# A projection in the order channels, then halves, with 2,048-byte runs of q, k and v in DRAM, and six of 32 PSUM copies on VectorE

**Profile.** The page is one execution under the profiler, slowest core; times in us unless marked ns, Lnnn a source line. Parts: engine busy times, 40 slices in busy tenths (PEclk is TensorE's granted clock), DMA queues, the critical chain, the costliest instruction groups (busy, mean ns, idle before and its releaser), DMA issues. The chain is left out here.

```text
span 14313.4 us, 230556 instructions
## 1 busy us (share of the span) xinstructions
PE 13110.7 (92%) x75776; PEld 10999.4 (77%) x75776; DVE 11895.8 (83%) x14129; ACT 8996.5 (63%) x11182; POOL 4830.0 (34%) x3792
## 2 busy tenths in 40 slices
PE   6888977777777789999999999969999999999999
PEld 5888866566555667777777777749999999999999
DVE  4444478898888978888888888879999999999999
ACT  5888854454444557777777777745555555555555
POOL 1111111111111146666666666633333333333332
PEclk9999999999999999999999999989999999999999
DMA  6999976666656655555555555544444444444443
GB/s 155 239 238 237 241 241 221 235 208 221 238 202 223 224 149 146 135 134 144 145 138 134 142 146 140 134 122 112 125 128 127 125 124 117 127 126 125 128 127 88
DMA packets 2103362, 2329.41 MB, mean 163 GB/s; under 512 B 212737, under 2 KB 1991745, under 8 KB 2044225
## 3 DMA queue, kind: packets, MB, share of 16 engines
q1 hardware_dynamic: 1860354, 1839.83, 43.8%
q0 software_dynamic: 242688, 486.86, 15.9%
HBM read 1507.09 MB, written 817.40 MB: 162 GB/s over the span
## 5 line engine op out<-in xcount | busy, mean ns | idle before, releaser
L77 PE MATMUL e_ps<-e_xh,e_th 128*128 128x480 f32 (+7 forms) x8640 | 2946.2, 341 | 68.4 <-DVE e_xl L1413 68.3
L79 PE MATMUL e_ps<-e_xh,e_tl 128*128 128x480 f32 (+7 forms) x8640 | 2954.9, 342 | 0.0
L78 PE MATMUL e_ps<-e_xl,e_th 128*128 128x480 f32 (+7 forms) x8640 | 2947.8, 341 | 0.0
L77 PE MATMUL b_ps<-b_xh,b_th 128*128 128x512 f32 (+1 forms) x3456 | 1424.6, 412 | 707.5 <-DVE b_xl L647 707.5
L1060 DVE TENSOR_REDUCE c_nmax<-c_ps_s 128x2 f32<-128x512 f32 x2048 | 1407.8, 687 | 759.2 <-PE c_ps_s L915 707.4
L1020 ACT ACTIVATE c_prob<-c_ps_s,c_nmax 128x256 f32<-128x256 f32 x4096 | 1717.1, 472 | 406.8 <-DVE c_nmax L1060 378.8
L77 PEld LDWEIGHTS e_ps<-e_xh,e_th 128*128 128x128 f32 x8640 | 1621.4, 188 | 154.3 <-DVE e_xl L1413 70.1
L1351 POOL TENSOR_TENSOR e_g<-e_t 128x3777 f32<-128x3777 f32 x192 | 1244.9, 6484 | 1433.1 <-DVE e_xl L1413 1404.1
L78 PEld LDWEIGHTS e_ps<-e_xl,e_th 128*128 128x128 f32 x8640 | 1623.7, 188 | 86.9
L79 PEld LDWEIGHTS e_ps<-e_xh,e_tl 128*128 128x128 f32 x8640 | 1622.0, 188 | 80.4
L1383 ACT ACTIVATE e_th<-e_g 128x1920 fp32r<-128x1920 f32 x384 | 1579.5, 4113 | 5.7 <-PE e_ps L79 2.1
(11 more groups left out here) (148 smaller groups left out, 29003.4 us busy)
## 6 DMA issues: line engine op xcount, KB each, us to landing
e_t<-kpad POOLq DMA_DIRECT2D x384, 944.8 KB, 10.5
b_t<-in_w POOLq DMA_DIRECT2D x576, 192.0 KB, 12.8
q<-a_tok SPq DMA_DIRECT2D x64, 1536.0 KB, 17.8
k<-a_tok SPq DMA_DIRECT2D x128, 768.0 KB, 12.5
v<-a_tok SPq DMA_DIRECT2D x64, 1536.0 KB, 15.7
b_raw_v<-v SPq DMA_DIRECT2D x24, 4096.0 KB, 27.2
b_raw_q<-q SPq DMA_DIRECT2D x24, 4096.0 KB, 17.3
b_raw_k<-k SPq DMA_DIRECT2D x24, 4096.0 KB, 29.3
```

The costliest lines, as they stand in the source:

```text
L77: pe.matmul(out, w_hi, x_hi, start=start, stop=False)
L78: pe.matmul(out, w_hi, x_lo, start=False, stop=False)
L79: return pe.matmul(out, w_lo, x_hi, start=False, stop=stop)
```

**Starting point.**

- median of 3 runs: 14,324.24 us (14,321.1 to 14,330.78)
- profiled execution, its own time: 14,315.08 us
- span of the profile: 14,313.4 us
- mean granted TensorE clock: 0.982
- busy: PE, DVE, ACT, POOL: 13,110.7 (92%), 11,895.8 (83%), 8,996.5 (63%), 4,830.0 us (34%)
- DMA: 2,103,362 packets, 2,329.41 MB, 1,991,745 packets under 2 KB
- stretch with work on a_ps (projection): up to about 1,850 us

**Reference program.**

```python
# --- layer 0 (conv_preact) ---
x = x + _L0_conv_ref(_gn(x), ...)
# --- layer 1 (conv_preact) ---
x = x + _L1_conv_ref(_gn(x), ...)

def _L0_conv_ref(x, w_qk, b_qk, w_q5, b_q5, w_k5, b_k5, w_v, b_v, w_cape, b_cape):
    qk = conv2d(x, w_qk, b_qk, pad=0)
    q, k = jnp.split(qk, 2, axis=1)
    v = conv2d(x, w_v, b_v, pad=0)
    cape = conv2d(v, w_cape, b_cape, pad=2, groups=DIM)
    q = im2cswin(conv2d(q, w_q5, b_q5, pad=2, groups=DIM) + cape)
    k = im2cswin(conv2d(k, w_k5, b_k5, pad=2, groups=DIM) + cape)
    vw = im2cswin(v)
    q = q * SCALE
    attn = jax.nn.softmax(jnp.einsum('whqd,whkd->whqk', q, k), axis=-1)
    out = jnp.einsum('whqk,whkd->whqd', attn, vw)
    ...
    return windows2img(out, H_SP, W_SP, H, W) + cape
```

**Patch.** The loop over channel halves is outside and the loop over width halves inside. `a_tok` becomes two tiles, one for each half of the channels, each with both halves of the width; q, k and v in DRAM hold two groups of eight channels side by side for each image, so that a run of a store is 2,048 bytes. An image leaves in four transfers at two points, where it was eight at four points. Products 11, 12, 13, 28, 29 and 30 of each image's 32 are copied by VectorE, the others by ScalarE; the counter of free PSUM slots becomes one for each slot, and two of the splits move to other products. The depthwise stage loads q, k and v with 32 runs of 1,024 bytes on each partition, and the attention stage loads v in two transfers instead of one, in runs of 512 bytes as before.

```diff
+    uses = lambda k, s: sum(slot(j) == s for j in range(k))
+    EACH = [uses(4 * PAIRS, s) for s in range(SLOTS)]
+    BY_DVE = (11, 12, 13, 28, 29, 30)
...
-        tok = [[sb(f"a_tok{h}{c}", [P, NC, WH]) for c in range(2)] for h in range(2)]
+        tok = [sb(f"a_tok{c}", [P, NC // (2 * C8), 2, 2, C8 * WH]) for c in range(2)]
...
+        def place(k):
+            c, h, n = k // (2 * PAIRS), k // PAIRS % 2, k % PAIRS
+            return view(tok[c][:, :, :, :, :].rearrange("p g e h n -> p (g e h n)"), h * C8 * WH + 2 * n,
+                        [[1, 2], [2 * C8 * WH, NC // C8], [WH, C8]])
+
+        def product(k):
+            return ps[:, slot(k), :, 0:NC].rearrange("p b (g c) -> p b g c", c=C8)
...
-                for h in range(2):
-                    for c in range(2):
-                        u = 2 * h + c
-                        sp.wait_ge(prod_free, i * 32 + (PAIRS * (u + 1) + SLOTS))
+                for c in range(2):
+
+                    for s in range(SLOTS):
+                        sp.wait_ge(prod_free[s], i * EACH[s] + (uses(2 * PAIRS * (c + 1), s) + 1))
                         sp.sem_inc(passed, 1)
-                        out = [(0, 0, CHANNELS), (1, 0, NC - CHANNELS)] if c == 0 else \
-                            [(1, NC - CHANNELS, CHANNELS), (2, 0, CHANNELS)]
-                        o = 0
-                        for s, c0, c1 in out:
-                            dst = qkv[s][c0 // C8:c1 // C8, :, bass.ds(i, 1), h, :].rearrange("g p o n -> p (g o) n")
-                            piece = tok[h][c][:, o:o + c1 - c0, :].rearrange("p (g c) w -> p g (c w)", c=C8)
-                            sp.dma_start(dst, piece).then_inc(stored[u], 16)
-                            o += c1 - c0
+                    out = [(0, 0, CHANNELS), (1, 0, NC - CHANNELS)] if c == 0 else \
+                        [(1, NC - CHANNELS, CHANNELS), (2, 0, CHANNELS)]
+                    o = 0
+                    for s, c0, c1 in out:
+                        g0, g1 = c0 // (2 * C8), c1 // (2 * C8)
+                        dst = qkv[s][g0:g1, :, bass.ds(i, 1), :, :, :].rearrange("g p o e h n -> p (g o) (e h n)")
+                        piece = tok[c][:, o:o + g1 - g0, :, :, :].rearrange("p g e h n -> p g (e h n)")
+                        sp.dma_start(dst, piece).then_inc(stored[c], 16)
+                        o += g1 - g0
...
+            def take(i, k):
+
+                dve.wait_ge(prod, i * 32 + (k + 33))
+                dve.wait_ge(stored[k // (2 * PAIRS)], i * 32 + 32)
+                dve.tensor_copy(place(k), product(k)).then_inc(prod_free[slot(k)], 1)
...
+                if not first:
+                    for k in BY_DVE[:3]:
+                        take(i - 1, k)
...
+            def late(i):
+                for k in BY_DVE[3:]:
+                    take(i, k)
+
+            statistics(0, 0, 0, True)
             split(0, 0, 0)
             with dve.Fori(0, IMAGES // 2 - 1) as m:
                 i = m * 2
                 split(i, 0, 1)
                 statistics(m, 1, i + 1)
                 split(i + 1, 1, 0)
+                late(i)
                 split(i + 1, 1, 1)
                 statistics(m + 1, 0, i + 2)
                 split(i + 2, 0, 0)
+                late(i + 1)
...
-                act.wait_ge(prod, i * 32 + 16 * (h + 1))
+                act.wait_ge(prod, i * 32 + (3 + h) * PAIRS)
...
-                u, n = k // PAIRS, k % PAIRS
-                if n == 0:
-                    act.wait_ge(stored[u], i * 32 + 32)
+                c = k // (2 * PAIRS)
+                if k % (2 * PAIRS) == 0:
+                    act.wait_ge(stored[c], i * 32 + 32)
                 act.wait_ge(prod, i * 32 + (k + 33))
-                dst = view(tok[u // 2][u % 2][:, :, :].rearrange("p a b -> p (a b)"), 2 * n, [[1, 2], [WH, NC]])
-                act.activation(dst, ps[:, slot(k), :, 0:NC], ACT.Copy).then_inc(prod_free, 1)
+                act.activation(place(k), product(k), ACT.Copy).then_inc(prod_free[slot(k)], 1)
             def image(i, par, last):
                 for k in range(4 * PAIRS):
-                    take(i, k)
+                    if k not in BY_DVE:
+                        take(i, k)
+                    if k == 0:
+                        split_rest(i, par, 1)
                     if k == 1:
-                        split_rest(i, par, 1)
-                    if k == 3:
                         split_first(i, par, 1)
                     if not last and k == 2 * PAIRS + 2:
                         root(i + 1)
-                    if not last and k == 2 * PAIRS + 6:
+                    if not last and k == 3 * PAIRS - 1:
                         split_rest(i + 1, 1 - par, 0)
                     if not last and k == 3 * PAIRS:
                         split_first(i + 1, 1 - par, 0)
...
-                for h in range(2):
-                    pe.wait_ge(lo, i * 4 + 2 * (h + 1))
-                    pe.wait_ge(copied, i * 2 + (h + 1))
-                    for c in range(2):
+                for c in range(2):
+                    for h in range(2):
+                        if c == 0:
+                            pe.wait_ge(lo, i * 4 + 2 * (h + 1))
+                            pe.wait_ge(copied, i * 2 + (h + 1))
                         for n in range(PAIRS):
-                            k = (2 * h + c) * PAIRS + n
+                            k = (2 * c + h) * PAIRS + n
                             if not last and k == 2 * PAIRS - 2:
                                 group_sums(i + 1, 0)
                             if not last and k == 2 * PAIRS + 1:
                                 group_sums(i + 1, 1)
-                            pe.wait_ge(prod_free, i * 32 + (k + 2 if k < 2 else k + 1))
+                            pe.wait_ge(prod_free[slot(k)], i * EACH[slot(k)] + (uses(k, slot(k)) + 1))
...
-            def load(n, g):
-                sp.dma_start(raw[n][:, :], rows(scratch_in[n], g)).then_inc(landed[n], 16)
+            def load(n, g, e):
+
+                src = scratch_in[n][bass.ds(g, 1), :, :, e, :, :].rearrange("o p b h n -> (o p) b (h n)")
+                sp.dma_start(raw[n][:, :].rearrange("p (b n) -> p b n", b=IMAGES), src).then_inc(landed[n], 16)
...
-                    load("q", g + 1)
+                    load("q", m + i, 1 - i)
...
-                    sp.dma_start(tile(rv[h][:, :]), rows(qkv[2], i, h)).then_inc(v_landed[h], 16)
+                    for e in range(2):
+                        src = qkv[2][:, :, bass.ds(i, 1), e, h, :].rearrange("g p o n -> p (g o) n")
+                        sp.dma_start(pairs(rv[h])[:, :, e, :], src).then_inc(v_landed[h], 16)
...
-    qkv = [scratch(n, [CG, P, IMAGES, 2, C8 * WH]) for n in ("q", "k", "v")]
+    qkv = [scratch(n, [CG // 2, P, IMAGES, 2, 2, C8 * WH]) for n in ("q", "k", "v")]
```

More of the change, by code:

```diff
@@ L258, in project_phase @@
         sums = lambda o: ps_sums[:, o:o + 1]
-        w_src = tok[1][1][:, 0:3 * QKV // WH, :].rearrange("p a b -> p (a b)")
+        w_src = tok[1][:, :, :, :, :].rearrange("p g e h n -> p (g e h n)")
         src = [w_src[:, n * QKV:(n + 1) * QKV] for n in range(3)]
@@ L263, in project_phase @@
         x_landed = [sem(f"a_x_landed{i}") for i in range(2)]
-        stored = [sem(f"a_stored{i}") for i in range(4)]
-        steps, summed, rooted, normed, hi, copied, lo, prod, prod_free, bn, passed = (sem("a_" + n) for n in (
-            "steps", "summed", "rooted", "normed", "hi", "copied", "lo", "prod", "prod_free", "bn", "passed"))
+        stored = [sem(f"a_stored{i}") for i in range(2)]
+        steps, summed, rooted, normed, hi, copied, lo, prod, bn, passed = (sem("a_" + n) for n in (
+            "steps", "summed", "rooted", "normed", "hi", "copied", "lo", "prod", "bn", "passed"))
+        prod_free = [sem(f"a_prod_free{i}") for i in range(SLOTS)]
         block = ctx.enter_context(nc.Block())
+        def place(k):
[4 more added lines that the diff above has]
+            return ps[:, slot(k), :, 0:NC].rearrange("p b (g c) -> p b g c", c=C8)
         @block.sync
@@ L309, in _ @@
                 image(IMAGES - 2 + par, par, False)
-            for u in range(4):
-                sp.wait_ge(stored[u], 32 * (IMAGES + 1))
+            for c in range(2):
+                sp.wait_ge(stored[c], 32 * (IMAGES + 1))
         @block.gpsimd
         def _(pool):
-            for u in range(4):
-                pool.sem_inc(stored[u], 32)
+            for c in range(2):
+                pool.sem_inc(stored[c], 32)
             for h in range(2):
@@ L330, in _, with statistics @@
             dve.tensor_tensor(w_rest_lo[:, :], src[2][0:BIAS_HI + 1, :], w_rest_lo[:, :].bitcast(F32), ALU.subtract).then_inc(w_split, 1)
-            def statistics(m, par, i):
+            def take(i, k):
+                dve.wait_ge(prod, i * 32 + (k + 33))
+                dve.wait_ge(stored[k // (2 * PAIRS)], i * 32 + 32)
+                dve.tensor_copy(place(k), product(k)).then_inc(prod_free[slot(k)], 1)
```

(29 more changed lines are left out.)

**Forecast.** The prediction took DMA to bound the projection at 52.9 us an image before, TensorE at 46.0 us after: 6.9 us times 32 saves 221 us, other stages zero. 14,324 less 221 is 14,103, given as 14,100 us, between 14,010 and 14,190.

**Effect.** Faster: a run takes 1.7% less time than it did.

The changed kernel takes 14,074.24 us (median of 4 runs, 14,068.47 to 14,078.26), beside 14,322.67 us for the kernel before on the same chip: a ratio of 0.9828, 95% interval 0.9811 to 0.9845. Its profiled execution has a span of 14,066.7 us.

A forecast was written before the change was run, and what follows sets the result against it.

The forecast's parts named there:

- The DMA engines set the projection's pace: Projection before the change: DMA busy share 1.08 at 238 GB/s, 12.6 MB and 52.9 us an image.
- 2,048-byte runs are what frees them: Projection stores: 2,048-byte runs instead of 512 give 333 GB/s, 37.8 us an image, so transfers leave the path.
- TensorE then sets 46.0 us an image, 221 us saved: Projection: 43.1 us of matmuls plus 2.9 us an image; 6.9 us saved times 32 images, 221 us.
- mask products and stalls: Projection: 2.9 us an image for sixteen mask products and short stalls at the splits and VectorE's six copies.
- The start: Projection before the change: 52.9 us an image, from 32 ScalarE copies of 1.653 us each.
- The depthwise stage changes by zero: Depthwise stage: 1,024-byte loads put at zero; ScalarE's waits for small matrices may move tens of us either way.
- the old run as 16 KB: Depthwise loads of q, k and v before the change: taken as one run of 16 KB per partition.
- Copies on VectorE take TensorE's waits away: Projection: ScalarE keeps 26 copies and four splits, 38.8 us an image; VectorE has room for six, about 1.2 us each.
- The strongest way to lose: Projection stays at 52.9 us, depthwise loads cost 362 us more transfer, a quarter shows: 14,415 us; chance of slower 0.04.

The follow-up runs named there:

- the cut: Kernel before with each projection store split in two, even and odd groups of channels, addresses as before: 14,197.5 us, ratio 0.9814.

**Why the time was forecast nearly right, and the steps behind it were not.**

**What the 248 us are, stated by themselves.** Two things, both of the layout of q, k and v in DRAM. About 160 us come in the depthwise stage, from loads that now run over 1,024 bytes a piece instead of 32 KB, so that the small matrices `b_t` on the other DMA queue no longer land late: with such loads alone in the kernel before, it took 14,161.0 instead of 14,315.3 us, and with the long runs put back into the changed kernel it took 14,255.6 us. About 111 us come in the projection, from DRAM addresses that its stores step through: with only the distances padded in the kernel before, by one image, the projection took 1,540 instead of 1,667 us (the latter in the trace of another set of runs) and the kernel 14,197.5 us. Some 24 us go off again: 12 of them are a longer gap between the two stages and 9 a longer attention stage, but kernels of either layout show that stage at 4,370 or at 4,380 us, so these 9 are not read as an effect. The order of channels and halves and the six copies on VectorE gained nothing and rather cost: with both, but the old layout, the kernel took 14,374.5 us beside 14,311.7 us before, and in the new layout with 512-byte stores 14,090.0 us, where the old order with all copies on ScalarE took 14,039.3 us (in another set, the kernel before within 4 us of its time in the first). The copies alone made no difference (14,073.3 beside 14,074.2 us), so what costs is the order or the moments that moved with it; which of them is open.

**The DMA engines set the projection's pace: right.** Their share of 1.08 fell to 0.88, ScalarE's waits for stores, 103 us in 1,000, went away, and an image took 48.6 instead of 52.1 us.

**2,048-byte runs are what frees them: wrong.** I took the 333 GB/s of a stretch with long runs against the 238 GB/s of the projection as the price of 512 bytes. With the changed order and layout and 512-byte runs the kernel took 14,090.0 us, 16 us from the changed kernel, and the old order with 512-byte runs in the new layout took 14,039.3 us (ratio 0.9808, 0.9792 to 0.9824, beside 0.9828, 0.9811 to 0.9845, of the changed kernel). The plainest case is the kernel before with padding alone, its 512-byte runs and its transfers kept: the projection took 1,540 us. So long runs are not needed; whether they would have been enough at the old distances was not tried. In the mean over the queue, of which 98% are 512-byte stores, a packet took 48.2 ns where a transfer steps through groups 4,096 KB apart with partitions 32 KB apart; with 4,224 KB and 33 KB, or with every other group in a transfer of its own, it took 36.8 ns. That the memory serves addresses at such distances badly when they are in flight together fits all the kernels run here, but that is an inference; no record shows the memory itself. The Trainium skill, page "DMA: Bandwidth & Descriptors", section "Latency and other measured facts", has that copies slow down where rows in DRAM stand a large power of two apart, and that a few KiB of padding restore the rate. The padded run agrees with the cure (one more KB between partitions, 128 KB between groups). It is not simply the power of two that decides here: 64 KB and 8,192 KB, the changed layout, are fast, though all kernels that have them also use 2,048-byte runs or stores cut in more pieces.

**TensorE then sets 46.0 us an image, 221 us saved: right engine, wrong size.** The measured figures are 1,555.3 / 32 = 48.6 us and 111 us. From 500 to 1,500 us the changed kernel makes 6,576 matmuls of the products, 20.55 images, and TensorE is busy 938.9 us, 913.0 of them with these matmuls. So an image has 44.4 us of them where I had 43.1, counted from 25 that followed each other without a break; right behind a wait the timeline shows one at 0.40 instead of 0.29 us, and the rest of the 1.3 us is not taken apart. For mask products and stalls I had allowed 2.9 us together. They are 4.3 us: 1.3 us for the mask products, the rest of TensorE's busy time, and 3.0 us of waits for ScalarE's copies (63 waits, 61.1 us in 1,000), behind the two pairs of splits. No wait ahead of the mask products falls into this stretch. The start was off as well: 52.9 us, read from the middle of the stage, is 1,666.7 / 32 = 52.1 us over all of it. The two errors, 2.6 and 0.8 us, times 32 are 109 of the 110 us that are missing.

**The depthwise stage changes by zero: wrong, by 160 us, the larger part of the gain.** The row that showed it was read: ScalarE's wait for the small matrices, of which I said that it might move by tens of us either way. Its size was not taken: over 2,700 us of that stage it is 285.5 us in 21 waits, one of 13.6 us in the mean in each group of channels. With loads in one long run a `b_t` transfer took up to 43.5 us to land, more than the ring of eight tiles covers (ScalarE waited 14.5 us in the group where the longest took 42.4 us); with 1,024-byte runs it took at most 20.5 us and the wait was gone, while the loads themselves took longer (k: 29.3 us before, 41.1 us after, in the median). Of the 160 us, 121 are idle time of TensorE and 38 the same matmuls at a higher clock: behind each stall some ran at a granted clock of 0.50. I also had the old run as 16 KB; a load is 4,096 KB over 128 partitions, so it was 32 KB.

**Copies on VectorE take TensorE's waits away: no effect.** All 32 on ScalarE gave 14,073.3 us beside 14,074.2 us. ScalarE was then busy 881 of 1,000 us in the projection, against 758 with six of the copies on VectorE, and kept up.

So 14,100 us was close by luck: 110 us too much in one stage, 160 us too little in another and 24 us lost elsewhere nearly cancelled. The sum was not right. The strongest way to lose (long transfers in 1,024-byte runs cost the depthwise stage 90 us) had the cost right in kind and the sign of its effect wrong.

**What to carry to other kernels.**

A DMA share of one says that the engines are held, not why: before paying for longer runs, change only the distance in DRAM between what one transfer and its neighbours touch. Here one unused image of padding in the kernel before gives the projection all that the change gave it and a little more (1,540 against 1,555 us). When small transfers that the critical engine needs share DMA engines with long-run transfers, look at the longest time to landing, not the median, and try shorter runs for the large ones; and count a stall of TensorE with the slow matmuls behind it. Padding with the old order and 1,024-byte loads together was not tried.

**What the runs showed of the hardware that was not expected.**

- The packets of the projection, 98% of them 512-byte stores, took 48.2 or 36.8 ns in the mean, by their DRAM addresses alone (padding) or by how the same addresses were dealt out to transfers (the cut).
- Loads at a higher DMA cost made a stage faster: share 0.66 to 0.81, stage 3,217 to 3,058 us.
- The longest landing of a 192 KB transfer on the other queue went from 43.5 to 20.5 us when its neighbours' runs went from 32 KB to 1 KB. With the long runs alone put back it was 48.7 us.
- The kernel before took 14,312 to 14,323 us in three sets of runs and 14,468.2 us (14,446.76 to 14,498.52) in the fourth, while the cut and the padded kernel in that set took 14,197.5 us with a projection of 1,540 us, as the old order in the new layout had in another set. No profile of the slower runs of the kernel before was taken, so where its 150 us went is open.
